# Moving two elementwise passes of the local softmax from GpSimd to VectorE

**Trace summary.** One profiled execution on the slowest core, in us unless ns is written; L12 is line 12 of the kernel. 1 busy time (PEld: TensorE's weight loads), 2 busy tenths in 40 slices (PEclk: granted clock), 3 DMA queues, 4 the chain that ended last, 5 costly groups with the idle time before them and its releaser, 6 DMA issues.

```text
span 614.3 us, 13782 instructions
## 1 busy us (share of the span) xinstructions
PE 485.2 (79%) x4664; PEld 396.6 (65%) x4664; DVE 369.4 (60%) x1467; ACT 356.3 (58%) x1147; POOL 177.3 (29%) x285
## 2 busy tenths in 40 slices
PE   0834677789769779778987976759899997999992
PEld 0522465566656667566665755648788996999992
DVE  1356788859967967995995897876047341112110
ACT  0358889687768787968777877865314320111110
POOL 4040432502422330360252233442023531222221
PEclk9967689659668777975966977769999997999997
DMA  8010170100010010039900000130459451693223
GB/s 277 16 44 1 43 267 19 43 3 10 1 46 10 2 45 3 11 89 305 291 7 3 12 0 2 56 115 2 147 185 372 110 142 32 177 293 52 35 37 85
DMA packets 38249, 52.03 MB, mean 85 GB/s; under 512 B 3953, under 2 KB 31857, under 8 KB 38161
## 3 DMA queue, kind: packets, MB, share of 16 engines
q1 hardware_dynamic: 21584, 23.15, 13.2%
q10 hardware_dynamic: 11808, 18.88, 9.2%
q0 software_dynamic: 4784, 9.12, 6.4%
HBM read 35.40 MB, written 16.79 MB: 85 GB/s over the span
## 4 chain that ended last, share of the span: by engine, by line
PE 42%; DVE 21%; ACT 17%; POOL 10%; issue 6%; DMA 1%; SPq 1%; POOLq 0%; ACTq 0%; DVEq 0%
ACT junk L668 12%; PE bank L1160 7%; PE bank L1170 7%; DVE junk L798 5%; PE bank L495 4%; PE bank L467 4%; PE bank L1312 4%; PE bank L1323 3%; POOL e L934 2%; POOL guess L909 2%; PE bank L564 2%; DVE st_scores L785 2%; PE bank L480 2%; PE bank L514 2%; POOL lists L1282 2%
## 5 line engine op out<-in xcount | busy, mean ns | idle before, releaser
L668 ACT ACTIVATE junk<-scores,u_it 128x256 bf16<-128x256 f32 x440 | 217.0, 500 | 19.6 <-POOL u_it L913 11.4
L798 DVE SCALAR_TENSOR_TENSOR junk<-scores,u_it,blank 128x256 bf16<-128x256 f32 x200 | 86.5, 480 | 3.1 <-POOL u_it L913 3.1
L668 ACT ACTIVATION_READ_ACCUMULATOR junk<-scores,u_it 128x1 f32 x440 | 84.9, 193 | 0.0
L1176 ACT ACTIVATE scores<-bank 128x512 f32<-128x512 f32 x24 | 14.3, 597 | 80.0 <-PE bank L1160 80.0
L434 PE MATMUL bank<-wv,ctxT 128*128 128x256 f32 x128 | 46.1, 538 | 8.9 <-ACT scores L605 8.9
L785 DVE BATCH_NORM_STATS2 st_scores<-scores 128x6 f32<-128x256 f32 x128 | 43.3, 411 | 10.2 <-ACT scores L605 9.4
L434 PEld LDWEIGHTS bank<-wv,ctxT 128*128 128x128 f32 x128 | 35.3, 283 | 21.5 <-ACT scores L605 14.0
L375 POOL TENSOR_SCALAR ve<-mv 128x1 f32<-128x1 f32 x24 | 5.7, 237 | 143.8 <-DVE mv L369 143.6
L392 PE MATMUL bank<-ident,xn 128*128 128x128 f32 x74 | 17.0, 328 | 35.8 <-DVE xn L381 31.5
L605 ACT ACTIVATE scores<-bank 128x512 f32<-128x512 f32 x64 | 34.1, 606 | 13.0 <-PE bank L448 12.9
L448 PE MATMUL bank<-kT,q_bd 32*128 32x256 f32 x256 | 33.8, 474 | 9.5 <-ACT kT L600 8.3
(11 more groups left out here) (190 smaller groups left out, 1071.1 us busy)
## 6 DMA issues: line engine op xcount, KB each, us to landing
lists<-blank SPq DMA_DIRECT2D x1, 9540.0 KB, 37.6
ctxT<-in_ctxT SPq DMA_DIRECT2D x8, 512.0 KB, 4.1
wup<-in_upT ACTq DMA_DIRECT2D x4, 1024.0 KB, 5.2
wdn<-in_downT ACTq DMA_DIRECT2D x4, 1024.0 KB, 8.7
wup<-in_upT POOLq DMA_DIRECT2D x2, 1024.0 KB, 8.2
wdn<-in_downT POOLq DMA_DIRECT2D x2, 1024.0 KB, 11.0
scores<-in_upT ACTq DMA_DIRECT2D x2, 1024.0 KB, 5.6
scores<-in_downT ACTq DMA_DIRECT2D x2, 1024.0 KB, 9.1
```

Of the source, the lines that this page charges most:

```text
L668: last = act.activation(junk[:, b, j, :], s_sb[i][:, b, j, :], ACT.Relu, bias=u_it[:, it, b, j:j + 1], accum_out=f_it[:, it, b, j:j + 1])
L798: last = dve.scalar_tensor_tensor(out=junk[:, b, j, :], in0=s_sb[i][:, b, j, :], scalar=u_it[:, it, b, j:j + 1], in1=zeros, op0=ALU.add, o ...
```

**Starting point.**

| | us |
|---|---|
| median of three runs | 613.79 |
| profiled execution, its own time | 616.49 |
| its span in the trace | 614.3 |
| busy: PE (TensorE) | 485.2 (79%) |
| busy: DVE (VectorE) | 369.4 (60%) |
| busy: ACT (ScalarE) | 356.3 (58%) |
| busy: POOL (GpSimd) | 177.3 (29%) |

**Reference program.**

```python
attn = jnp.einsum('bhsd,bhswd->bhsw', q, kw) * scale
attn = jax.nn.softmax(attn, axis=-1)
out = jnp.einsum('bhsw,bhswd->bhsd', attn, vw)
```

**Modification.** The two 128 x 1024 passes, the subtraction of the maximum and the multiplication by the reciprocal of the sum, are issued by VectorE, right behind the reduction and the reciprocal that they read. GpSimd's list loses both steps. The semaphores that they raise, and who waits for them, stay the same.

```diff
@@ ORDER, main loop (the drain's list loses the same steps of tiles 6 and 7)
     "POOL": """
-        F:stats C:proj B:out C:router C:logits F:xb F:start0 B:windows B:sum2 F:start1""",
+        F:stats C:proj B:out C:router C:logits F:xb F:start0 F:start1""",
...
@@ dve_back
                 dve.tensor_reduce(mx2[:, :, :], a2[:, :, :, :], axis=AX_X, op=ALU.max).then_inc(sem("max2"), 1)
+                dve.wait_ge(*due("max2", t))
+                dve.tensor_tensor(e2[:, :, :, :].rearrange("p g n k -> p (g n) k"), a2[:, :, :, :].rearrange("p g n k -> p (g n) k"),
+                                  mx2[:, :, :].rearrange("p g n -> p (g n)").unsqueeze(2).to_broadcast([P, G * BT * KC, L]),
+                                  op=ALU.subtract).then_inc(sem("shifted2"), 1)
             if step == "sum2":
                 dve.wait_ge(*due("exp2", t))
                 dve.tensor_reduce(sm2[:, :, :], e2[:, :, :, :], axis=AX_X, op=ALU.add).then_inc(sem("sum2"), 1)
                 dve.wait_ge(*due("sum2", t))
                 dve.reciprocal(rs2[:, :, :], sm2[:, :, :]).then_inc(sem("rsum2"), 1)
+                dve.wait_ge(*due("rsum2", t))
+                dve.tensor_tensor(a2[:, :, :, :].rearrange("p g n k -> p (g n) k"), e2[:, :, :, :].rearrange("p g n k -> p (g n) k"),
+                                  rs2[:, :, :].rearrange("p g n -> p (g n)").unsqueeze(2).to_broadcast([P, G * BT * KC, L]),
+                                  op=ALU.mult).then_inc(sem("weights2"), 1)
@@ pool_back
-            if step == "windows":
-                pool.wait_ge(*due("max2", t))
-                pool.tensor_tensor(e2[...], a2[...], mx2[...], op=ALU.subtract).then_inc(sem("shifted2"), 1)
-            if step == "sum2":
-                pool.wait_ge(*due("rsum2", t))
-                pool.tensor_tensor(a2[...], e2[...], rs2[...], op=ALU.mult).then_inc(sem("weights2"), 1)
```

More of the change, by code:

```diff
@@ L101 @@
     "POOL": """
-        R:send0:0 R:send1:0 R:send2:0 R:send3:0 R:send4:0 C:proj:5 B:out:6 C:router:5 B:windows:6 B:sum2:6 E:add:0
-        C:proj:6 B:out:7 C:router:6 E:add:1 B:windows:7 B:sum2:7 E:add:2 E:add:3 C:proj:7 R:send0:1 R:send1:1 E:add:4
+        R:send0:0 R:send1:0 R:send2:0 R:send3:0 R:send4:0 C:proj:5 B:out:6 C:router:5 E:add:0
+        C:proj:6 B:out:7 C:router:6 E:add:1 E:add:2 E:add:3 C:proj:7 R:send0:1 R:send1:1 E:add:4
         C:router:7 R:send0:2 E:add:5 E:add:6 E:add:7""",
@@ L931, in pool_back @@
                 pool.tensor_tensor(x1b[:, :], x1[:, :], bpr[:, :], op=ALU.add).then_inc(sem("x1b"), 1)
-            if step == "windows":
-                pool.wait_ge(*due("max2", t))
-                pool.tensor_tensor(e2[:, :, :, :].rearrange("p g n k -> p (g n) k"), a2[:, :, :, :].rearrange("p g n k -> p (g n) k"),
-                                   mx2[:, :, :].rearrange("p g n -> p (g n)").unsqueeze(2).to_broadcast([P, G * BT * KC, L]),
-                                   op=ALU.subtract).then_inc(sem("shifted2"), 1)
-            if step == "sum2":
-                pool.wait_ge(*due("rsum2", t))
-                pool.tensor_tensor(a2[:, :, :, :].rearrange("p g n k -> p (g n) k"), e2[:, :, :, :].rearrange("p g n k -> p (g n) k"),
-                                   rs2[:, :, :].rearrange("p g n -> p (g n)").unsqueeze(2).to_broadcast([P, G * BT * KC, L]),
-                                   op=ALU.mult).then_inc(sem("weights2"), 1)
             if step == "proj":
```

**After the run.** About level: a run takes 0.40% more time than it did.

The changed kernel took 617.63 us (median of 12 runs), the kernel before 615.19 us in 12 runs beside it: the ratio is 1.0040, 95% interval 1.0023 to 1.0056, so it is slower by about 2.4 us, 0.40%. The profiled execution took 618.79 us, with a span of 616.6 us.

A forecast was written before the change was run, and what follows sets the result against it. The prediction took VectorE to set the main loop's pass where the change acts. It added 0.75 us per pass, 4.5 us over six, and took 0.3 us off for the drain, giving 618.0 us, range 614.5 to 620.5.

The forecast's parts named there:

- VectorE sets the pass where the change acts: Main loop, from the scores' statistics to the test behind the last update: VectorE has next to no idle time, TensorE's flag matmul follows.
- The price of the two passes over 128 x 1024: On VectorE: 1.22 us estimated for each fp32 pass, 2.44 us together, plus some 0.05 us for two new waits.
- The stall that the subtraction on GpSimd caused: A VectorE operation on 128 x 16 values takes 1.92 us against about 0.18 us undisturbed, six times; VectorE gets back 1.74 us.
- The multiplication returns nothing: Softmax multiplication: it costs VectorE its whole length, since the statistics that ran beside it on GpSimd now wait.
- The sum per pass: VectorE in the main loop: 2.44 + 0.05 - 1.74 = 0.75 us more per pass, six times 4.5 us.
- The exponential's earlier start: ScalarE's exponential starts about 1 us sooner, but VectorE reaches its sum later than the exponential ends, so nothing is passed on.
- The term that was off: Drain: its two softmaxes lie beside expert matmuls that fill TensorE; 0.3 us taken off for stalls that go there.
- The rival in which ScalarE sets the pass: ScalarE's 1.04 us idle before the exponential comes back in six passes, about 607.6 us; chance of faster 0.12.

**Why the prediction was right, and which term was off.**

**The main cause.** The change is slower because in the main loop VectorE sets the pass where the change acts: its list between the maximum of the local softmax and the test behind the last update, which releases TensorE's flag matmul and with it the rest of the pass, became longer, 83.9 us instead of 80.1 us over six passes, 3.8 us. With only the subtraction on VectorE that stretch is 76.5 us and the kernel takes 0.9913 of the time before; with only the multiplication it is 87.4 us and the kernel takes 1.0132. The change as a whole, 1.0040, is the sum of a gain and a larger loss.

**How near the forecast came.** It said 618.0 us, and 617.63 us were measured. That the two times are so near is partly luck: the forecast started from 613.79 us and added 4.2 us, while the kernel before took 615.19 us when both were run side by side, and the change added 2.4 us. The direction and the mechanism were right; the rise was forecast 1.8 us too large.

**That VectorE sets the pass where the change acts** was right. With the subtraction alone moved, the stretch lost 3.6 us over six passes and the kernel became 5.4 us faster by the ratio (6.8 us by the medians, 616.17 to 609.34); with the multiplication alone moved, it gained 7.3 us and the kernel became 8.1 us slower by the ratio (7.2 us by the medians). VectorE does not set the whole pass. When matmuls were put into TensorE's idle wait in the kernel before, VectorE's stretch stayed at 80.1 us, the rest of five passes fell from 187.7 to 180.8 us, and the kernel took 0.9907 of its time.

**The price of the two passes over 128 x 1024.** Estimated at 1.22 us each from the reductions over the same array, they took 1.225 us and 1.224 us. Because instructions overlap a little at their ends, the next one starts 1.14 us behind (264.71 to 265.85 us for the subtraction); the waits for its own results cost 0.11 us each, not 0.05 us for both together, a figure for which no row had been named. The two misses cancel: 2.50 us for both passes, against 2.49 us.

**The stall that the subtraction on GpSimd caused** was right in size and in number. Before, a VectorE operation on 128 x 16 values took 1.92 us, from 0.01 us behind the start of GpSimd's subtraction to 0.03 us behind its end; with the subtraction on VectorE it takes 0.18 us. It stays at 1.92 us in all six passes when the multiplication alone is moved. That is why the subtraction, 1.23 us longer on VectorE's list, makes the kernel faster. The Trainium skill says in "SBUF — State Buffer", section "Who interferes with whom", that a VectorE instruction with two inputs in SBUF contends with a GpSimd instruction that reads there, and that the one that comes second blocks. The trace agrees, with 1.92 us against 0.18 us.

**The multiplication returns nothing.** Right as well: beside it on GpSimd VectorE ran statistics, 2.71 us for eight, and without it the eight take 2.70 us. So nothing was stalled there, and the whole length is added: with the multiplication alone moved, one pass from maximum to test takes 14.52 us against 13.28 us, 1.24 us more. That depends on what runs beside it: in the drain of the kernel before, a VectorE operation of two inputs on 128 x 16 values that fell beside the same multiplication (468.69 us) took 1.75 us, and 0.17 us once the multiplication ran on VectorE.

**The sum per pass.** The prediction said 0.75 us more, 4.5 us in six passes. The stretch grew by 0.66 us in the typical pass, because VectorE had waited some 0.08 us for the exponential, and by 0.63 us in the mean of six: 3.8 us, not 4.5 us.

**The exponential's earlier start** was dismissed because VectorE reaches its sum later than the exponential ends. That holds inside the loop: VectorE no longer waits for it. It doesn't hold at the loop's end, which is part of the next point.

**The term that was off is, by the profiles, the drain.** It was set at 0.3 us off for the last two softmaxes. In the profiles the changed kernel is 5.4 us late when VectorE reaches the last test of the loop (380.42 us against 375.07 us; 1.1 us of it were there before the first of the moved passes), and 2.3 us late at the end, so 3 us come back behind the loop. The rows of VectorE and TensorE at that place, before:

```profile
375.07 0.15 DVE L857 TENSOR_SCALAR far<-off 128x1 f32<-128x1 f32 x1
375.11 1.93 PE L564 MATMUL bank<-a2T,vz 64*32 64x64 f32 x64 [2.01 <-ACT a2T L646]
376.97 0.58 PE L457 MATMUL bank<-far,ones 128*128 128x1 f32 x2
```

and after:

```profile
378.20 1.15 PE L564 MATMUL bank<-a2T,vz 64*32 64x64 f32 x64 [1.64 <-ACT a2T L646]
380.42 0.15 DVE L865 TENSOR_SCALAR far<-off 128x1 f32<-128x1 f32 x1
380.63 0.58 PE L457 MATMUL bank<-far,ones 128*128 128x1 f32 x2 [1.28 <-DVE far L865]
```

Here the attention matmuls stand ahead of the flag in TensorE's list, and they wait for ScalarE (`a2T`). Before, the flag stood behind them and came 1.9 us behind the test. After, they are through early, and the flag runs 0.21 us behind the test. So of the 5.35 us of delay at the test 3.66 us are left at the flag. The next 1.2 us come back in the 24 matmuls of the next local attention's projections, on the chain before and after:

```profile
407.80 5.31 PE bank L514 x24
```

```profile
411.63 4.13 PE bank L514 x24
```

That is a matter of TensorE's clock in one execution: the same 24 take 4.6 to 5.5 us in the profiles with one half of the change, with the loop's passes or with the drain's passes alone. The last two softmaxes do not bring 3 us by themselves: with those alone moved the ratio was 1.0004 (0.9989 to 1.0020). But how much the drain gives back is not settled. From profile to profile the stretch from the last test to the end varies by 1.6 us in kernels with the loop as before (237.6 to 239.2 us), against 236.2 us after the change, so the profiles say 1.4 to 3 us. With all but the last two softmaxes moved, the profile has 236.1 us, yet the kernel took 1.0068 (1.0047 to 1.0089), about 4 us more (3 to 5.5 us by the interval), which is the loop's 3.8 us with nothing back.

**The rival in which ScalarE sets the pass**, with 607.6 us, did not come true. ScalarE's idle time before the exponential went away in four of six passes, yet the passes became longer.

**The clock was a side effect.** In the typical pass TensorE idles 4.06 us instead of 2.19 us before the flag, and the attention matmuls behind it run at the lower of its two levels (granted clock 0.50, 1.96 us; before 0.92, 1.19 us); over five passes they take 9.7 us instead of 7.3 us. But the stretch from one test to the next maximum, in which they lie, is 188.2 us instead of 187.7 us over five passes, so most of it is returned later in the pass: in the one shown, the eight matmuls of the next query projection take 1.16 us instead of 2.08 us. With the multiplication alone on VectorE the attention matmuls are as slow (1.95 us) at more than three times the cost, which this cause could not explain.

**What to carry to other kernels.**

Price a move between engines for each operation by itself: here two alike passes over one array were moved together, and one was worth -0.9% and the other +1.3%. The better change was the subtraction alone, with 609.34 us (0.9913 of the kernel before). Look at what the receiving engine does while the other one works: where it is stalled beside the operation, it takes the work over for less than its length; where it works on undisturbed, the whole length is added. And where a static loop ends in a drain with another order of steps, a delay in the loop need not arrive at the end.

**What had not been expected of the hardware.**

- The stall goes the other way too. After the change a GpSimd operation on 128 x 8 values took 1.07 us beside VectorE's subtraction (264.92 us, in the timeline of the changed kernel) and 0.20 us elsewhere; it ends with that subtraction. In that pass it delays nothing: GpSimd's guess is ready at 266.91 us, and ScalarE starts its next evaluation at 267.10 us, behind the exponential.
- Matmuls whose result nobody reads made the kernel before faster. With 14 of them in the wait before the flag it took 0.9907 of its time, although the flag came 0.8 us later in a pass; from test to next maximum five passes took 180.8 us instead of 187.7 us. The mean granted clock of TensorE in the profile was 0.882 of full speed instead of 0.839, and the attention matmuls took 1.17 us in each of the five passes, at a granted clock of 1.00 in the one shown above.
- A 128 x 128 fp32 matmul with 128 columns counts as two records in the profile, and 28 of them back to back took 6.42 us, 0.23 us each.
